# One-hots by pairs of edges, and where the bins stand among TensorE's products, in the first layer of a graph network

**Profiler page.** One profiled execution on the slowest core, in us unless ns is written; L12 is line 12 of the kernel. 1 busy time (PEld: TensorE's weight loads), 2 busy tenths in 40 slices (PEclk: granted clock), 3 DMA queues, 4 the chain that ended last, 5 costly groups with the idle time before them and its releaser, 6 DMA issues.

```text
span 4635.6 us, 78354 instructions
## 1 busy us (share of the span) xinstructions
PE 4306.1 (93%) x29751; PEld 2105.9 (45%) x29752; DVE 2624.9 (57%) x6899; ACT 1324.1 (29%) x2063; POOL 2811.6 (61%) x2740
## 2 busy tenths in 40 slices
PE   1489998898899999999999999999999999999998
PEld 0234444343444434555554554554555555555554
DVE  5699998899899941222223455454344443454545
ACT  1666666666666630000101111111011110000001
POOL 0375665556655505777764776763777774776674
PEclk7699999999999999999999999999999999999999
DMA  5355555555555567666677666668677778666664
GB/s 59 104 166 176 180 177 180 169 177 172 174 178 180 177 201 212 202 198 199 192 204 225 194 192 188 191 193 218 202 204 208 205 209 237 196 188 192 189 192 131
DMA packets 943556, 861.49 MB, mean 186 GB/s; under 512 B 235004, under 2 KB 887336, under 8 KB 943081
## 3 DMA queue, kind: packets, MB, share of 16 engines
q1 hardware_dynamic: 828552, 727.56, 52.0%
q0 software_dynamic: 74880, 115.33, 9.9%
q10 hardware_dynamic: 39746, 13.52, 1.6%
HBM read 715.92 MB, written 140.26 MB: 185 GB/s over the span
## 4 chain that ended last, share of the span: by engine, by line
PE 74%; DVE 18%; issue 2%; DVEq 1%; ACT 1%; POOL 1%; DMA 1%; SPq 1%; ACTq 0%; POOLq 0%
PE dense_sum L1589 18%; PE pair L1589 16%; PE dense_sum L1620 13%; PE pair L1620 9%; DVE work L1320 5%; PE pair L1581 4%; DVE work L1318 4%; DVE onehot L1129 4%; PE window L1429 2%; PE conv L1517 2%; PE window L1435 1%; PE side L1502 1%; PE conv L1520 1%; PE pair L1435 1%; PE pair L1517 1%
## 5 line engine op out<-in xcount | busy, mean ns | idle before, releaser
L1589 PE MATMUL dense_sum<-counts,parts 128*128 128x448 fp8e4 x5880 | 1355.0, 353 | 8.3 <-DMA counts<-matrix 5.6
L625 POOL DMA_INDIRECT row_parts<-table_a,index_all x928 | 966.2, 1041 | 520.9 <-issue 290.6
L625 POOL DMA_INDIRECT row_parts<-table_b,index_all x928 | 964.5, 1039 | 498.0 <-issue 372.5
L845 ACT CAST counts<-pair 128x784 fp8e4<-128x784 f32 x1120 | 894.9, 813 | 452.5 <-PE pair L1581 424.7
L1581 PE MATMUL pair<-work 128*128 128x392 bf16 x2240 | 708.8, 339 | 124.1 <-DVE work L1320 92.3
L1589 PEld LDWEIGHTS dense_sum<-counts,parts 128*128 128x128 bf16 x5880 | 553.5, 98 | 528.0 <-issue 98.4
L1589 PE MATMUL pair<-counts,parts 128*128 128x448 fp8e4 x3920 | 789.9, 353 | 0.0
L1620 PE MATMUL dense_sum<-counts,parts 128*64 128x448 fp8e4 x5880 | 739.3, 362 | 0.0
L1320 DVE TENSOR_SCALAR work<-iota_x,work 128x392 bf16<-128x392 f16 x2240 | 726.0, 324 | 0.0
L673 POOL DMA_INDIRECT row_parts<-table_x,index_all x464 | 609.0, 1312 | 127.0 <-issue 117.5
L1318 DVE TENSOR_SCALAR work<-count,work 128x128 bf16<-128x128 bf16 x2240 | 588.3, 263 | 104.6 <-PE pair L1581 100.8
(11 more groups left out here) (206 smaller groups left out, 2844.6 us busy)
## 6 DMA issues: line engine op xcount, KB each, us to landing
counts<-matrix SPq DMA_DIRECT2D x700, 784.0 KB
matrix<-counts SPq DMA_DIRECT2D x140, 784.0 KB, 3.8
row_parts<-table_a,index_all POOLq DMA_INDIRECT x928
row_parts<-table_b,index_all POOLq DMA_INDIRECT x928
edge_in<-in_edge_attr_dram SPq DMA_DIRECT2D x195, 64.0 KB
table_a<-turned_parts SPq DMA_DIRECT2D x56, 168.0 KB
table_b<-turned_parts SPq DMA_DIRECT2D x56, 168.0 KB
row_parts<-table_x,index_all POOLq DMA_INDIRECT x464
```

The lines of the kernel that those rows point to most:

```text
L625: pool.indirect_dma_start(out=row_parts[:, k, j, :], out_offset=None, in_=tables[layer], in_offset=bass.IndirectOffsetOnAxis(ap=of_tile(j) ...
L845: act.copy(to[:, :, :, i, :], pair_bank[number % 2][:, :, 0:COLUMNS].rearrange("p i (b c) -> p i b c", c=SPAN), saturate=False).then_inc(S ...
L1589: pe.matmul(dense_of(layer, batch), parts[:, c * CHUNK + i, 0:2 * D], counts_of(slot, i), start=first, stop=False)
```

**Timings so far.**

| | before |
|---|---|
| median of 3 runs | 4655.27 us |
| the profiled execution | 4637.31 us |
| its span | 4635.6 us |
| busy share of the span: TensorE, VectorE, ScalarE, GpSimd | 93%, 57%, 29%, 61% |
| mean granted TensorE clock | 0.979 |
| chain that ended last: TensorE, VectorE | 74%, 18% |
| bins of layer 0: lane one-hots, block and target one-hots, products | 2,240 each |

**Computes.**

```python
def conv(h, W, b):                       # layers 0, 1, 2
    m = jnp.concatenate([h[dst], h[src], edge_attr], axis=1) @ W + b
    return jax.ops.segment_sum(m, dst, num_segments=n_nodes)
def _gcn_conv(x, W, b, src, dst, norm, n_nodes):   # layers 3, 4
    h = x @ W
    msgs = h[src] * norm[:, None]
    return jax.ops.segment_sum(msgs, dst, num_segments=n_nodes) + b
```

**Patch.** Lanes of four bins are made by one instruction instead of four. They lie in a ring of their own, with the lanes of two bins side by side as the innermost dimension, and the target row that they are compared with is held doubled (count_two). The one-hots of the units are laid out in the same way, by pairs of edge tiles; TensorE reads both with a step of two elements. Columns of block and target stay one instruction a bin. In TensorE's list, the first two bins stand alone, one high product follows each of the other 14, and the low products come unbroken after them. Lanes of edges are held in bf16 rather than float32, which takes one step of the decoding into another buffer. To make room, the source indices of the gathered groups are no longer held all at once, but loaded through three slots, group by group, in every layer. One iota is left out of the setup. The diff, cut:

```diff
+    INDEXES = 3
...
+    LANE_BINS = 4
+    LANE_RING = 3
...
-    def bins_at(slot):
-        return FIRST_BINS + 1 + slot * (PER_WINDOW - FIRST_BINS) // (CHUNK + CHUNK // 2)
...
-        index_all = sb("index_all", [P, LOOSE, TILES], I32)
+        index_held = sb("index_held", [P, INDEXES, TILES], I32)
...
+        count_two = sb("count_two", [P, WINDOW, 2], BF16)
...
+        count_16 = iota_x[:, 0:WINDOW]
+        onehot_two = onehot[:, :, :, :].rearrange("p k j w -> p k (j w)")
+        onehot_two = onehot_two.rearrange("p k (h w j) -> p k h w j", w=WINDOW, j=2)
...
+        lane_ring = build[:, 0:lane_words].bitcast(BF16).rearrange(
+            "p (r h w j) -> p r h w j", r=LANE_RING, h=LANE_BINS // 2, j=2)
+        ring = build[:, lane_words:lane_words + ring_words].bitcast(BF16).rearrange("p (r c) -> p r c", r=RING)
...
+            def index_load(number):
+
+                i = number % LOOSE
+                slot = number % INDEXES
+                held = TAIL if i == LOOSE - 1 else P
+                of = src[edges + i * GROUP:edges + i * GROUP + held * TILES]
+                if number >= INDEXES:
+                    gathered = number - INDEXES
+                    sp.wait_ge(landed[gathered % 2], (gathered // 2 + 1) * TILES * 16)
+                sp.dma_start(index_held[0:held, slot, :], of.rearrange("(p j) -> p j", j=TILES)).then_inc(index_in[slot], 16)
...
+                def hot_lanes(t, i):
+
+                    d, v = divmod(t, CHUNKS)
+                    b = v * PER_WINDOW + LANE_BINS * i
+                    number = t * PER_WINDOW // LANE_BINS + i
+                    slot = number % LANE_RING
+                    reach(dve, S["bin_done"], (number - LANE_RING + 1) * LANE_BINS)
+                    lanes = lane_h[d % 2][:, b:b + LANE_BINS].rearrange("p (h o j) -> p h o j", o=1, j=2)
+                    dve.tensor_tensor(lane_ring[:, slot, :, :, :],
+                                      count_two[:, :, :].unsqueeze(1).to_broadcast((P, LANE_BINS // 2, P, 2)),
+                                      lanes.to_broadcast((P, LANE_BINS // 2, P, 2)), ALU.is_equal).then_inc(S["lane_hot"], 1)
...
-                    dve.tensor_scalar(ring[:, slot, 0:P], count_16[:, :], lane_f[d % 2][:, b:b + 1], None,
-                                      ALU.is_equal).then_inc(S["bin_hot"], 1)
-                    dve.tensor_scalar(ring[:, slot, P:P + COLUMNS], iota_x[:, :], x_f[d % 2][:, b:b + 1], None,
+                    dve.tensor_scalar(ring[:, slot, :], iota_x[:, :], x_f[d % 2][:, b:b + 1], None,
                                       ALU.is_equal).then_inc(S["bin_hot"], 1)
...
                     if t < BUILT:
-                        for j in range(4):
-                            hot_bin(t, 4 * i + j)
+                        hot_lanes(t, i)
+                        for j in range(LANE_BINS):
+                            hot_bin(t, LANE_BINS * i + j)
...
                 def unit(u):
-                    hot_group(S["summed"], u, UNITS[u][1], u % 2)
+                    reach(dve, S["summed"], u - 1)
+                    near_two = of_group(near, UNITS[u][1]).rearrange("p (h o j) -> p h o j", o=1, j=2)
+                    dve.tensor_tensor(onehot_two[:, u % 2, :, :, :],
+                                      count_two[:, :, :].unsqueeze(1).to_broadcast((P, TILES // 2, WINDOW, 2)),
+                                      near_two.to_broadcast((P, TILES // 2, WINDOW, 2)),
+                                      ALU.is_equal).then_inc(S["onehot_ready"], 1)
...
-                    pe.wait_ge(S["bin_hot"], 2 * number + 2)
-                    pe.matmul(pair_bank[pair % 2][:, number % 2, 0:COLUMNS], ring[:, slot, 0:P],
-                              ring[:, slot, P:P + COLUMNS], start=True, stop=True).then_inc(S["bin_done"], 1)
+                    lane = number % LANE_BINS
+                    pe.wait_ge(S["lane_hot"], number // LANE_BINS + 1)
+                    pe.wait_ge(S["bin_hot"], number + 1)
+                    pe.matmul(pair_bank[pair % 2][:, number % 2, 0:COLUMNS],
+                              lane_ring[:, number // LANE_BINS % LANE_RING, lane // 2, :, lane % 2],
+                              ring[:, slot, :], start=True, stop=True).then_inc(S["bin_done"], 1)
...
+                def onehot_of(k):
+                    return [onehot_two[:, k, j // 2, :, j % 2] for j in range(TILES)]
...
-                    bins_done = [0]
-                    bins_until(FIRST_BINS)
-                    if has_chunk:
-                        chunk_ready(0, t)
-                        for i in range(CHUNK):
-                            bins_until(bins_at(i))
-                            chunk_high(0, t, i)
-                    else:
-                        bins_until(PER_WINDOW)
+                    for i in range(PER_WINDOW):
+                        if t < BUILT:
+                            sum_bin(t, i)
+                        if has_chunk and i == PER_WINDOW - CHUNK:
+                            chunk_ready(0, t)
+                        if has_chunk and i >= PER_WINDOW - CHUNK:
+                            chunk_high(0, t, i - (PER_WINDOW - CHUNK))
...
-                    for first in range(0, CHUNK, 2):
-                        bins_until(bins_at(CHUNK + first // 2))
-                        if has_chunk:
-                            chunk_low(0, t, first, first + 2)
-                    bins_until(PER_WINDOW)
+                    if has_chunk:
+                        chunk_low(0, t)
```

More of the change, by code:

```diff
@@ L216, in bass_gnn_resnorm @@
         build = work[:, 0:3, :, :].rearrange("p n k c -> p (n k c)")
[L217 to L225, removed]
+        lane_words = LANE_RING * LANE_BINS * P // 2
+        ring_words = RING * COLUMNS // 2
+        lane_ring = build[:, 0:lane_words].bitcast(BF16).rearrange(
+            "p (r h w j) -> p r h w j", r=LANE_RING, h=LANE_BINS // 2, j=2)
+        ring = build[:, lane_words:lane_words + ring_words].bitcast(BF16).rearrange("p (r c) -> p r c", r=RING)
+        at = lane_words + ring_words
+        outside, lane_and_x, x_f0, x_f1 = (build[:, at + n * BINS:at + (n + 1) * BINS] for n in range(4))
+        key_i = bin_i = outside.bitcast(I32)
+        x_i = lane_i = lane_and_x.bitcast(I32)
+        x_f = (x_f0, x_f1)
+        at += 4 * BINS
+        lane_h = [build[:, at + n * BINS // 2:at + (n + 1) * BINS // 2].bitcast(BF16) for n in range(2)]
+        at += BINS
+        key_tile = build[0:BINS, at:at + P]
+        assert at + P <= 6 * BATCH
         def of_words(whole, at, rows, columns):
@@ L298, in bass_gnn_resnorm @@
                  "part_high part_rest part_mid rows_ready row_done rstd_ready sums_done passages uneven_ready "
-                 "floor zeroed tail_stored keyed keys_out keys_stored line_done index_in "
+                 "floor zeroed tail_stored keyed keys_out keys_stored line_done "
                  "hist_hot hist_summed hist_held prefix_ready cuts_ready cuts_out cuts_in "
-                 "key_landed key_turned decode_step decoded bin_hot bin_done evicted").split()
+                 "key_landed key_turned decode_step decoded lane_hot bin_hot bin_done evicted").split()
         S = {n: sem(n) for n in names}
@@ L307, in bass_gnn_resnorm @@
         counts_landed = [sem(f"counts_landed{k}") for k in range(SLOTS)]
+        index_in = [sem(f"index_in{k}") for k in range(INDEXES)]
         parts_landed = [sem(f"parts_landed{c}") for c in range(CHUNKS)]
@@ L411, in _ @@
             edges = SCATTERED * GROUP
-            sp.wait_ge(S["cleared"], 7)
+            sp.wait_ge(S["cleared"], 6)
             sp.dma_start(by_group[0:pairs - 1, :],
@@ L428, in _ @@
                          dst[full:E].rearrange("(p j) -> p j", j=TILES)).then_inc(S["dst_in"], 16)
[L429 to L432, removed]
+            def index_load(number):
[7 more added lines that the diff above has]
+                sp.dma_start(index_held[0:held, slot, :], of.rearrange("(p j) -> p j", j=TILES)).then_inc(index_in[slot], 16)
+            for number in range(INDEXES):
+                index_load(number)
             sp.wait_ge(S["prep"], 7)
@@ L589, in _ @@
                         stores_at(layer, q)
+                        if q - 1 in plan.group_of:
+                            number = layer * LOOSE + plan.group_of[q - 1] + INDEXES
+                            if number < LAYERS * LOOSE:
+                                index_load(number)
                         if layer == 0:
@@ L614, in _ @@
         def _(pool):
-            pool.iota(count_i[:, 0:P], pattern=[[1, P]], base=0, channel_multiplier=0).then_inc(S["const_i"], 1)
+            pool.iota(count_i[:, 0:COLUMNS], pattern=[[1, COLUMNS]], base=0, channel_multiplier=0).then_inc(S["const_i"], 1)
             pool.wait_ge(S["const"], 2)
@@ L648, in _ @@
             pool.wait_ge(S["cuts_in"], 16)
-            pool.wait_ge(S["index_in"], 32)
             is_uneven = pool.value_load(uneven[0:1, 0:1], min_val=0, max_val=1)
@@ L672, in gather_tile @@
```

(70 more changed lines are left out.)

7 lines of the change are left out of this document (1 added, 6 removed).

**Effect.** The kernel now needs 3.2% less time.

The changed kernel took 4502.55 us (median of 4 runs, 4500.11 to 4507.36) against 4653.11 us for the kernel before in the same runs (4640.96 to 4663.43): a ratio of 0.9679, 95% interval 0.9653 to 0.9704, some 150 us. The profiled execution has a span of 4498.3 us, 137.3 us less than before, and all of it comes from layer 0: the last bin product starts at 1528.0 us where it started at 1674.4, 146.4 us earlier.

A forecast was written before the change was run, and what follows sets the result against it. TensorE was to set layer 0's pace: 6.2 + 1.5 + 1.3 + 0.7 = 9.7 us a position, 9.9 with waiting. About 1.05 us less over some 137 positions is 145 us: 4,510 us, between 4,430 and 4,590.

The forecast's parts named there:

- the kernel was bound by VectorE's one-hots in layer 0: Layer 0: VectorE carries the greater part of a 10.96 us position, TensorE its tail; the change takes work from VectorE.
- the verdict hangs little on the rate of the paired instruction: Layer 0: VectorE falls from about 9.9 to 8.1 or 6.1 us a position, below TensorE either way.
- The lanes' price: VectorE in layer 0: lanes take 4.2 us a position, falling to 2.4, or 1.2 if pairs double the rate.
- unbroken low products give back 0.8 us a position: TensorE in layer 0: 14 low products a position fall from 165 to 108 ns each, giving back 0.8 us.
- the long term of the sum: Layer 0: ScalarE's 6.5 us of evictions beside high products, about two left behind, make that stretch about 6.2 us.
- The other terms of the sum: Layer 0, in series after the high products: lows 1.5 us, edge and loose sums 1.3, stages' products 0.7.
- the crowding of bins is the strongest way to lose time: Layer 0: TensorE waits for every eviction; 0.3 us lost a position gives 4,700 us; slower by over 0.5%: 0.06.
- the later layers keep their time: Layers 1 to 4: TensorE is full, so time stays; index loads in threes lie off the path.

**Why the prediction was right, and where its reasons failed.**

The time was 4502.55 us, where 4,510 was forecast within 4,430 to 4,590; the position of layer 0 (one window of the matrix built, one chunk multiplied) came out at 9.91 us where 9.9 was forecast. The main cause of the gain is that the pairs of edges innermost let VectorE make its one-hots at nearly twice the rate: four lanes take 416 instead of 681 ns in one instruction, a unit 686 instead of 1,208. Everything else kept, taking the pairs away brought the kernel to 4710.83 us with the new order of TensorE's products and to 4705.62 with the old one; with the pairs and the old order it took 4495.15 us. The pairs are worth about 210 us, more than the whole gain of 150. Most of that is VectorE's own time. With the lanes alone paired the kernel took 4598.39 us, between the two; over the three kernels each microsecond more of VectorE's work went with 0.9 to 1 us more in the position. A part may come over GpSimd, whose lines hold 5.0% of the chain of waits from 700 to 1500 us without the pairs and none of it with them; no run separates the two.

- **That the kernel was bound by VectorE's one-hots in layer 0, and that relieving them would pay: right.** VectorE's work in a position fell from 9.96 to 7.93 us, the position from 10.96 to 9.91 us, and the last bin product moved from 1674.4 to 1528.0 us.
- **That the verdict hangs little on the rate of the paired instruction, because TensorE sets the pace at either: wrong, and the gravest step.** At the unpaired rate the change would have been a loss of over 1%. Two sizes failed. The lanes' price was taken as 16 x 0.262 = 4.2 us, from whole durations. A lane one-hot holds VectorE for 0.16 to 0.18 us only, since the next instruction starts before it ends, so the price was 2.6 to 2.9 us, and one unpaired instruction of 0.60 us for four spares little. The terms themselves had shown it: lanes, columns and units add up to 11.1 us by their durations, where VectorE was busy for 9.96 in all. And VectorE was expected at 8.1 us a position without the higher rate and 6.1 with it; it measured 9.67 and 7.93. The Trainium skill, page "Perfetto Trace Analysis", section "Optimizing Scalar/DVE Operations", gives VectorE some 60 ns of overhead an instruction on SBUF and says that the profile shows about twice that, since half of it overlaps with the next instruction. The trace agrees in size: the starts lie 0.16 us apart for durations of 0.25, an overlap of 0.09 us, somewhat more than that half.
- **That unbroken low products give back 0.8 us a position: the price was right, the gain was not there.** They fell from 165 to 109 ns each. But the new order on the old kernel made it slower, 4699.26 us, and the old order on the new one cost nothing, 4495.15. On the old kernel it was VectorE that lost: while TensorE does low products and edge sums in one piece it uses none of the bins' one-hots, the ring that holds six of them fills, and VectorE stood still for 1.31 us a position instead of 0.78. With the pairs TensorE lost it itself: against the old order it was spared 0.60 us of work a position, and before its bins it waited for empty banks for 2.43 us instead of 0.90.
- **That evictions, crowded beside the high products, set the long term of the sum (6.2 us): wrong.** With evictions of half the size, 486 instead of 818 ns, eight to a position, the kernel took 4493.14 us, 9 us less. The other terms of the sum were met: low products 1.5 us, edge and loose sums 1.3, the stages' products 0.7. What is left for bins, high products and their waits is 6.4 us, as forecast (6.2 and 0.2 of waiting), but it follows VectorE's work and not ScalarE's: 7.93, 8.70 and 9.67 us of VectorE's work made positions of 9.91, 10.68 and 11.55 us, with units and lanes paired, lanes alone, and none. That this one term met its size is luck, and so is part of the forecast time: of the 1.05 us a position that it expected, 0.8 were to come from the order, which brought none, and the relief of VectorE's one-hots, said to matter little, brought all.
- **That the crowding of bins is the strongest way to lose time: right in kind.** It is what made the order alone slower, by 0.53 us a position, to the 4,700 us that the forecast had named for it. But of the chain of waits of that kernel VectorE's lines hold 46% and ScalarE's, which were to be the cause, 1.4%.
- **That the later layers keep their time: nearly.** From the last bin product to the end there were 2961 us before (4635.6 - 1674.4) and 2970 us after (4498.3 - 1528.0). Four more kernels that load the source indices by group (without pairs in either order, with lanes alone paired, and with pairs in the old order) lie at 2969 to 2971 us; the old kernel with the new order, which holds all indices at once, lies at 2964. Some 6 to 9 us seem to be the price of those loads; that was not isolated.

The rate itself has a rule in the notes: the Trainium skill, page "VectorE: DVE Perf Modes", section "What auto-detection actually checks", says that the engine takes a mode of two elements at once if every tensor is 16-bit with a step of one. The trace agrees: with the edge's number repeated along the row (step zero) 512 more elements cost 527 ns (1,208 - 681), with pairs 270 ns (686 - 416).

**What to carry to other kernels.**

Price short VectorE instructions by the distance between starts in the timeline, not by their durations: merging four that overlap took VectorE's work in a position from 9.96 to 9.67 us only, while a layout that gives the operands a real innermost step of one brought four lanes from 0.60 to 0.34 us. When two engines hand over through a small ring, a long stretch in which the consumer takes nothing is paid by the producer: here the low products became a third cheaper and the old kernel became slower. And test an order of work apart from the relief that it came with: here the relief carried 150 us and the order none.

**What was not expected of the hardware.**

- TensorE reads weights and moving columns at a step of two elements at no price that shows. Weight loads of the bins, which read the lanes as weights, take 97 ns in either kernel (700 to 1500 us). The edge sums, which move a unit's one-hot through, take 220 ns in either:

```profile
L1429 PE MATMUL window<-onehot,edge_held 128*64 128x128 bf16 x840 | 64.1, 220 | 3.6 <-POOL edge_held L666 3.6
...
L1472 PE MATMUL window<-onehot,edge_held 128*64 128x128 bf16 x912 | 70.9, 220 | 0.1
```

- GpSimd's work on its own data differs between the kernels. Its gathers by line, 700 to 1500 us, then one subtraction (shortest, median and longest in ns), in the kernel before, the kernel after, and the kernel without pairs in the new order:

```profile
L673 POOL DMA_INDIRECT row_parts<-table_x,index_all x252 | 327.0, 1298 | 68.6 <-issue 63.4
...
L664 POOL TENSOR_TENSOR edge_held<-edge_held x105: 393/412/6654, 699.5 to 1489.7; 128x128 f32<-128x128 f32 x105
```

```profile
L695 POOL DMA_INDIRECT row_parts<-table_x,index_held x269 | 302.7, 1125 | 73.6 <-issue 71.3
...
L684 POOL TENSOR_TENSOR edge_held<-edge_held x116: 394/496/4798, 701.9 to 1496.8; 128x128 f32<-128x128 f32 x116
```

```profile
L695 POOL DMA_INDIRECT row_parts<-table_x,index_held x236 | 322.5, 1366 | 64.8 <-issue 63.0
...
L684 POOL TENSOR_TENSOR edge_held<-edge_held x98: 398/818/6397, 709.4 to 1494.8; 128x128 f32<-128x128 f32 x98
```

The median of the same subtraction is 412, 496 and 818 ns; a few last over 2 us, 5 of the first kernel's, 2 of the second's and 19 of the third's, so that the means (785, 789 and 1,318 ns) hide the first step. The same gather takes 1,298, 1,125 and 1,366 ns on average. The Trainium skill, page "GPSIMD Engine Reference", section "Specifications", says that GpSimd shares its SBUF interfaces with VectorE and contends with its instructions in a two-port mode or of two SBUF inputs. The subtraction, slowest where VectorE spends most time on instructions of two inputs, agrees; the gather, which became faster with the pairs, does not follow this alone, and no run here separates the causes.
